# A staggered order of the LayerNorm prologue in an eight-core transformer block

### What does this kernel compute?

```python
# x: (8, 2048, 2048) f32, H = 16 heads of D = 128
y = layernorm(x)                                   # over the last axis, eps 1e-5
q, k, v = split(y @ w_qkv, 3)                      # by head: (b, n, H, D)
q, k = rope(q), rope(k)
q, k = layernorm(q) * ln_scale + ln_bias, layernorm(k) * ln_scale + ln_bias
a = tril((q @ k.T) ** 4)
o = (a / a.sum(-1)) @ v
x = x + layernorm(o @ w_out)
bw = where(w >= 0, 1, -1) * mean(abs(w), axis=1)   # binarized weight
x = x + layernorm(layernorm(x) @ bw.T + bias)
```

### Which lines change?

The block's work is spread over four steps of a common count k. In step k, DVE takes the statistics of block k, the reciprocal and shift of block k-1, the aggregate of block k, and rope of block k-3. ACT makes the copies of block k-2, LNC of block k-1, the root of block k, and v of block k-3. TensorE projects block k-2 and then transposes block k-1. The instructions, buffers and semaphore counts are the same; only their order on the three engines differs.

```diff
@@ tensor_program
-            for m in range(MC + 1):
-                if m < MC:
+            for k in range(MC + 2):
+                if k >= 2:
+                    for b in range(4):
+                        project(0, k - 2, b)
+                m = k - 1
+                if 0 <= m < MC:
                     w.wait_ge(lnc, m + 1)
                     for half in range(2):
                         w.wait_ge(xev, 2 * (m - 1) + half + 1)
...
                         mm.then_inc(xtr, 1)
-                if m >= 1:
-                    for b in range(4):
-                        project(0, m - 1, b)
@@ vector_program
-            for m in range(MC + 2):
-                if m < MC:
-                    xm, x = XM[m % 2], XIN[m % 5]
-                    w.wait_ge(d_x[m % 5], 16 * (m // 5 + 1))
-                    w.wait_ge(xag, m)
+            for k in range(MC + 3):
+                if k < MC:
+                    w.wait_ge(d_x[k % 5], 16 * (k // 5 + 1))
+                    w.wait_ge(xag, k)
                     for nb in range(4):
                         v.bn_stats(XST[:, nb * 6:nb * 6 + 6],
-                                   x[:, nb * 512:(nb + 1) * 512]).then_inc(xst, 1)
-                    w.wait_ge(xst, 4 * (m + 1))
-                    w.wait_ge(lnc, m - 1)
-                    v.bn_aggr(xm[:, 0:2], XST[:]).then_inc(xag, 1)
-                if m == 2:
+                                   XIN[k % 5][:, nb * 512:(nb + 1) * 512]).then_inc(xst, 1)
+                if 1 <= k <= MC:
+                    xm = XM[(k - 1) % 2]
+                    w.wait_ge(xsd, k)
+                    v.reciprocal(xm[:, 3:4], xm[:, 2:3]).then_inc(xrc, 1)
+                    w.wait_ge(xrc, k)
+                    v.tensor_scalar(xm[:, 4:5], xm[:, 0:1], xm[:, 3:4], -1.0, AOT.mult,
+                                    AOT.mult).then_inc(xnm, 1)
+                if k < MC:
+                    w.wait_ge(xst, 4 * (k + 1))
+                    w.wait_ge(lnc, k - 1)
+                    v.bn_aggr(XM[k % 2][:, 0:2], XST[:]).then_inc(xag, 1)
+                if k == 3:
                     w.wait_ge(d_ct, 16)
                     w.wait_ge(d_st, 16)
-                if m >= 2:
-                    rope(0, m - 2)
-                if m < MC:
-                    w.wait_ge(xsd, m + 1)
-                    v.reciprocal(xm[:, 3:4], xm[:, 2:3]).then_inc(xrc, 1)
-                    w.wait_ge(xrc, m + 1)
-                    v.tensor_scalar(xm[:, 4:5], xm[:, 0:1], xm[:, 3:4], -1.0, AOT.mult,
-                                    AOT.mult).then_inc(xnm, 1)
+                if k >= 3:
+                    rope(0, k - 3)
@@ scalar_program
-            for m in range(MC + 2):
-                if m < MC:
-                    xm = XM[m % 2]
-                    w.wait_ge(xag, m + 1)
-                    s.activation(xm[:, 2:3], xm[:, 1:2], ACTF.Sqrt,
-                                 bias=cp(C_EPS)).then_inc(xsd, 1)
-                if 1 <= m <= MC:
+            for k in range(MC + 3):
+                if 2 <= k < MC + 2:
                     for half in range(2):
-                        w.wait_ge(xtr, 2 * (m - 1) + half + 1)
+                        w.wait_ge(xtr, 2 * (k - 2) + half + 1)
...
-                if m >= 2:
-                    values(0, m - 2)
-                if m < MC:
+                if 1 <= k <= MC:
+                    m = k - 1
                     w.wait_ge(xnm, m + 1)
                     w.wait_ge(xtr, 2 * (m - 1))
                     s.activation(LNC[:, (m % 2) * E:(m % 2 + 1) * E], XIN[m % 5],
...
+                if k < MC:
+                    xm = XM[k % 2]
+                    w.wait_ge(xag, k + 1)
+                    s.activation(xm[:, 2:3], xm[:, 1:2], ACTF.Sqrt,
+                                 bias=cp(C_EPS)).then_inc(xsd, 1)
+                if k >= 3:
+                    values(0, k - 3)
```

More of the change, by code:

```diff
@@ L640, in values @@
                              ACTF.Identity).then_inc(vp, 1)
-            for m in range(MC + 2):
-                if m < MC:
-                    xm = XM[m % 2]
-                    w.wait_ge(xag, m + 1)
-                    s.activation(xm[:, 2:3], xm[:, 1:2], ACTF.Sqrt,
-                                 bias=cp(C_EPS)).then_inc(xsd, 1)
-                if 1 <= m <= MC:
+            for k in range(MC + 3):
+                if 2 <= k < MC + 2:
                     for half in range(2):
-                        w.wait_ge(xtr, 2 * (m - 1) + half + 1)
-                        s.activation(AP(LNXT, half * 8 * N + (m - 1) * 128,
+                        w.wait_ge(xtr, 2 * (k - 2) + half + 1)
+                        s.activation(AP(LNXT, half * 8 * N + (k - 2) * 128,
                                         [[KC * N, 128], [N, 8], [1, 128]]),
@@ L660, in scalar_program @@
                     s.activation(LNC[:, (m % 2) * E:(m % 2 + 1) * E], XIN[m % 5],
-                                 ACTF.Identity, bias=xm[:, 4:5],
-                                 scale=xm[:, 3:4]).then_inc(lnc, 1)
+                                 ACTF.Identity, bias=XM[m % 2][:, 4:5],
+                                 scale=XM[m % 2][:, 3:4]).then_inc(lnc, 1)
+                if k < MC:
[5 more added lines that the diff above has]
+                    values(0, k - 3)
             for kind, h, a, bb in steps():
```

### What did one profiled run look like?

How to read it: one execution, slowest core, us unless ns; L and a number is a source line. 1 busy time by engine, 2 the same in 40 slices (tenths; PEclk the granted TensorE clock), 3 DMA queues, 4 the chain that set the end, 5 groups by cost and what they waited for, 6 DMA issues and landing times.

```text
span 1681.8 us, 31175 instructions; the slowest of 8 cores (1675.7 to 1681.8 us)
## 1 busy us (share of the span) xinstructions
PE 1437.3 (85%) x9224; PEld 822.2 (49%) x9224; DVE 1109.8 (66%) x2980; ACT 829.4 (49%) x1673; POOL 201.8 (12%) x368
## 2 busy tenths in 40 slices
PE   2555899999999999999999999705679999999994
PEld 1333555666665665566566566403334444444442
DVE  3444687877877787787787778705246666666664
ACT  3444146776777767677677776716201212111112
POOL 0000011112122121111112212201100000000000
PEclk8777999999999999999999999857799999999997
DMA  9222342352444345245244432793563243324211
GB/s 256 100 103 43 53 78 47 64 108 57 70 90 75 65 77 101 45 71 108 58 71 88 70 64 45 97 172 57 150 213 101 100 125 101 125 101 125 88 50 75
DMA packets 191267, 155.17 MB, mean 92 GB/s; under 512 B 168160, under 2 KB 176352, under 8 KB 182784
## 3 DMA queue, kind: packets, MB, share of 16 engines
q0 software_dynamic: 22656, 94.45, 24.0%
q1 hardware_dynamic: 168448, 58.73, 16.7%
HBM read 132.19 MB, written 29.36 MB: 96 GB/s over the span
## 4 chain that ended last, share of the span: by engine, by line
PE 69%; DVE 11%; issue 7%; ACT 5%; DMA 3%; another core or an unknown queue 2%; POOL 1%; DVEq 0%; ACTq 0%; SPq 0%; POOLq 0%
PE PQ L327 31%; PE PB L396 13%; PE PC L409 13%; PE PSA L360 5%; PE PV L377 5%; ACT XB L676 3%; DVE T L440 2%; ACT LNC L660 2%; DMA ST<-stab 2%; DVE T L443 2%; PE PSA L343 1%; DVE QR L449 1%; DVE XB L550 1%; DVE QST L456 1%
## 5 line engine op out<-in xcount | busy, mean ns | idle before, releaser
L327 PE MATMUL PQ<-WH,LNXT 128*128 128x384 bf16 x4096 | 782.1, 333 | 18.9 <-ACT VPAD L639 12.9
L327 PEld LDWEIGHTS PQ<-WH,LNXT 128*128 128x128 bf16 x4096 | 404.2, 100 | 297.8 <-issue 55.9
L676 ACT ACTIVATE XB<-PSA 128x512 bf16<-128x512 f32 (+3 forms) x640 | 330.2, 521 | 54.3 <-DVE LNC L528 42.1
L681 ACT ACTIVATE S4B<-XB 128x512 bf16<-128x512 bf16 (+3 forms) x380 | 220.5, 580 | 54.5 <-ACT XB L676 1.7
L396 PE MATMUL PB<-LNXT,AT 128*128 128x512 bf16 x1024 | 226.9, 383 | 9.2 <-DVE X L579 9.0
L440 DVE TENSOR_TENSOR T<-PQ,CT 128x256 f32<-128x256 f32 x256 | 107.8, 421 | 189.1 <-PE PQ L327 183.7
L360 PE MATMUL PSA<-QFM,KFM 128*128 128x512 bf16 (+3 forms) x640 | 225.9, 358 | 7.7 <-ACT XB L676 6.6
L409 PE MATMUL PC<-SW,L2F 128*128 128x512 fp8e4 x1024 | 223.3, 379 | 0.0
L396 PEld LDWEIGHTS PB<-LNXT,AT 128*128 128x128 bf16 x1024 | 100.9, 99 | 133.4 <-issue 15.3
L731 POOL TENSOR_TENSOR S4B<-S4B,TRI 128x128 bf16<-128x128 bf16 x160 | 79.4, 497 | 700.0 <-ACT S4B L681 695.8
L409 PEld LDWEIGHTS PC<-SW,L2F 128*128 128x128 bf16 x1024 | 100.1, 98 | 120.9
(11 more groups left out here) (94 smaller groups left out, 1076.7 us busy)
## 6 DMA issues: line engine op xcount, KB each, us to landing
WH<-wqkv POOLq DMA_DIRECT2D x16, 1536.0 KB, 14.3
X<-xb POOLq DMA_DIRECT2D x16, 1024.0 KB, 5.2
out<-X POOLq DMA_DIRECT2D x16, 1024.0 KB, 4.7
XB<-fwt POOLq DMA_DIRECT2D x16, 512.0 KB, 16.2
attn_sc<-AFM SPq DMA_DIRECT2D x16, 512.0 KB, 4.2
LNXT<-wout POOLq DMA_DIRECT2D x4, 2048.0 KB, 38.8
AT<-attn_sc POOLq DMA_DIRECT2D x16, 512.0 KB, 6.0
XB<-xb SPq DMA_DIRECT2D x7, 1024.0 KB, 7.2
```

The source lines that it names most:

```text
L327: mm = t.matmul(PQ[m % 2][:, 0:384], LNXT[:, kc * N + m * 128:kc * N + m * 128 + 128], WH[par][:, kc * 384:(kc + 1) * 384], start=(kc == 0 ...
L676: s.activation(S2B[u % 4][:, 0:nj], PS[u % 4][:, 0:nj], ACTF.Square).then_inc(s2, 1)
L681: s.activation(S4B[u % 8][:, 0:nj], S2B[u % 4][:, 0:nj], ACTF.Square).then_inc(s4, 1)
```

### How fast was the old version?

| | |
|---|---|
| measured, three runs | 1687.24 us median (1686.7 to 1847.5) |
| profiled execution | 1683.39 us, span 1681.8 us |
| cores of that execution | 1675.7 to 1681.8 us, granted clock 0.942 to 0.947 |
| PE busy | 1437.3 us (85%) |
| DVE busy | 1109.8 us (66%) |
| ACT busy | 829.4 us (49%) |
| PE, L327, projections: busy | 782.1 us in 4096 matmuls |
| DVE, rope of a block: L440, L443, L449, two of L456 | 421, 415, 428, 2 x 285 ns |
| PE busy tenths, first slices of 42 us | 2 5 5 5 8 9 9 |
| granted clock, the same slices, tenths | 8 7 7 7 9 9 9 |

### Did it help?

New time over old: 0.9596, so faster.

The kernel takes 1619.1 us after the change (1619.06 and 1619.12, and 1617.4 in one more execution) against 1686.1 to 1687.2 us before: a ratio of 0.9596, with an interval of 0.9574 to 0.9618. By the medians, 1686.7 and 1619.1 us, that is 67.6 us less. In some executions of either kernel a whole die runs at a lower clock; those (1644.64 and 1877.99 us after) are left out of every comparison here, so the plain median of all executions after, 1631.88 us, is not the number to read.

A forecast was written before the change was run, and what follows sets the result against it. The prediction took the prologue to be bound by a closed chain of waits, with no engine full: 13 x (10.32 - 6.3) = 52 us, plus 2 us at block 2, gives 1687 - 54 = 1633 us, range 1620 to 1652.

The forecast's parts named there:

- where the gain lies, and that it stays: Prologue alone, the first 180 us: blocks pass faster, and the heads behind have no fixed date and move up whole; 54 us.
- the shorter round that is left: Prologue: projection of block k-2, half the transposes of block k-1, two ACT copies, next projection; 7.0 us with present durations.
- DVE, forecast at 5.1 us of work a block: Prologue: statistics 2.47 us, rope 1.8 us and small operations on DVE, about 5.1 us, staying just under the round.
- The wait left to TensorE: Prologue: TensorE idles under 2 us a block instead of nearly 5, so a higher granted clock, nearer 0.96, was expected.
- the price of the round: Prologue: 7.0 us with present durations, about 5.8 us with a projection of 3.05 us; 6.3 us a block taken.
- the 2 us it had: Prologue start: LNC of block 2 no longer waits for the rope tables at 33 us, 2 us more gain.
- which edit opens the round: Prologue: the reciprocal no longer stands behind rope on DVE, so LNC and rope leave the round of 10.32 us.
- The way to a slower kernel: Prologue: lists close into one serial round at half clock, 12.8 us a block, 1719 us; slower by over 2%: 0.02.

### Why was the prediction right in its direction and too small in its size?

**The main cause.** In the kernel before, TensorE's list has the transposes of block m ahead of the projection of block m-1. The transposes wait for LNC m, the normed block that ACT writes, so the projection waits for it too; LNC m waits on ACT and DVE for rope of block m-2, and that rope for the projection of block m-2. So LNC, transposes, projection, rope and the reciprocal ran strictly one behind the other, 10.32 us for each of 13 blocks. With the projection put ahead of the transposes it needs only the copies of its own block and runs while LNC is still at work, and the round is 5.49 us. The kernel before with this reordering of TensorE's list alone took 1620.2 and 1623.9 us, against 1619.1 us for the whole change and 1686.7 us for none of it. Its round was the same 5.50 us; its prologue ended 3.6 us later.

**The sum.** 13 x (10.32 - 5.49) is 62.8 us; LNC of block 2 starts at 32.99 and no longer at 35.55 us, 2.6 us; from the last LNC to the last rope it is 8.74 us after (104.34 to 113.08) and 10.69 before (169.73 to 180.42), 2.0 us. That makes 67.3 us, and 67.6 us were measured.

**Right: where the gain lies, and that it stays.** The prediction put the whole change into the prologue, took the heads behind it as movable, and named the shorter round that is left, of projection, half the transposes and ACT's two copies of them into the projection's input. The chain after consists of these: 2.76 + 0.46 + 1.94 us and 0.34 us of hand-overs, 5.50 us. DVE, forecast at 5.1 us of work a block, did stay below the round, though not by much: between 40 and 60 us it was busy for 17.7 of the 20 us, 4.9 us of each round. The wait left to TensorE, forecast at under 2 us, was 1.84 us.

**The step that failed: the price of the round.** The prediction found 7.0 us with the durations before and 5.8 us at the higher clock, and took 6.3 us between them, as if the clock would rise only in part; it gave no reason for that. The round measured 5.49 us. The clock rose fully: it was 1.00 from 30 to 113 us, where the kernel before had 0.50 to 0.72 in the transposes and 0.62 to 0.71 over each projection. The 5.8 us, which leave 0.4 us for half the transposes where 0.46 us were measured, were too high as well: they took 3.05 us for a projection, the average over all heads, slow ones of the prologue before among them, and the changed kernel's prologue took 2.76 us. The 0.8 us between 6.3 and 5.49 is 10.5 us over 13 blocks; with the 2.0 us at the end, which the sum left out, and 0.6 us more at the start than the 2 us it had, that is nearly all by which 1633 us (range 1620 to 1652) missed 1619.1 us.

**Also wrong: which edit opens the round.** The prediction said that LNC and rope leave the round because the reciprocal no longer stands behind rope. With the reciprocal moved ahead of rope in the kernel before, and nothing else, the round was 9.25 us and the kernel took 1666.5 us, because LNC then waits for ACT's copy of v, which itself waits for rope. And with TensorE's order alone the reciprocal still stood behind rope, and the round was 5.50 us. DVE's and ACT's whole new order without TensorE's left LNC and rope in the chain, with two blocks to a round of 13.62 us, and gave 1634.1 us: each side helps alone, but they don't add up. That the forecast came near is luck in this one respect: the change held TensorE's order too, which the prediction priced within the round that is left and did not name as what opens it. The edit that it named took the kernel from 1685.4 to 1666.5 us, 19 us where 54 us were forecast.

**Order and clock apart.** With the order of the kernel before, and 18 useless matmuls in each wait of TensorE, the clock stayed at 1.00 and the round was 8.46 us, at 1664 to 1666 us in all. So of the 4.83 us that a block lost, 1.86 us is the clock and the other 2.97 us is the order at the full clock. The clock followed from the order: TensorE's wait in a round fell from 4.8 us, in which or right behind which the clock went down to 1.2 GHz each time, to 1.84 us, around which it stayed at 2.4 GHz. The Trainium skill describes this, in "TensorE: Matmul & The Clock Gate", section "HAM oscillation — how this bites in real kernels": a wait that comes back in every pass lets the engine drop to the low rate, and each pass then begins there. This case's trace agrees in part. In six of thirteen rounds before, the transposes began and ran at 0.50 (1.86 us); in the other seven the clock was 1.00 to the end of the wait and fell within the transposes (0.65 to 0.72), and after the change it was 1.00 throughout. In the Trainium skill's example the wait is for a DMA, here it was for LNC on ACT.

**Forecast against.** The way to a slower kernel, the lists closing into one serial round of 12.8 us at half the clock, did not come about. With DVE's and ACT's order alone the round through rope did stay closed, but with two blocks in it.

### What carries over to other kernels?

When several in-order engines share a loop over blocks, follow the chain of waits round once and write down which list makes each engine wait. A place to cut it is where a later block's input stands ahead of an earlier block's ready work, and one cut may be enough: here a single reordering of TensorE's list gave 1620.2 and 1623.9 us, where all three lists gave 1619.1 us. Try the cut by itself before crediting it: the one that the prediction credited, the reciprocal, gave 1666.5 us. Price the new round with durations of the same instructions at the full clock, and if the cut takes most of TensorE's wait away, as here from 4.8 to 1.84 us, don't average the two clock levels. "Perfetto Trace Analysis" of the Trainium skill says in the section "Optimization Strategy" to look for the gaps on the engine within its regime and at what each waits for; the 92.6 us that the transposes waited for LNC before (15.8 us of it ahead of the first block), and the 27.1 us that the projections wait for the copies now, are such gaps.

### What did the runs show of the hardware?

At a granted clock of 0.50 the 16 transposes of a block took 1.86 us and at 1.00 they took 1.06 us. A projection took 4.58 us in a stretch with a mean clock of 0.54 (DVE's and ACT's new order without TensorE's) and 2.76 us at 1.00. Eighteen useless matmuls in each wait were worth 1.2% of the kernel's time: they kept the clock at 1.00.

One thing stays unexplained. The first projection of the changed kernel took 5.17 us, the pace of the low clock, in a stretch where the records show a granted clock of 1.00 (timeline, and the stretch in the columns above):

```profile
25.45 5.17 PE L327 MATMUL PQ<-WH,LNXT 128*128 128x384 bf16 x16 [1.44 <-ACT LNXT L649]
```

```profile
25.40:30.30 4.90, 4.85 (x16) 2.29 (x17) 3.29 (x9) 2.28 (x2) 0.00 (x0) 1.00 1.00 344
```

The kernel before shows the same: its first transposes, at 15.82 us, took 1.87 us, while the stretch from 10 to 20 us shows 1.00. From 30 us on pace and column agree in the changed kernel (2.76 us at 1.00). So at the start of a trace the pace of the matmuls tells more than that column.
